# Shifted attention with scores by sums over partitions, and a second soft-routing pass with its accumulator in PSUM

### Which function is being tuned?

```python
# attention over 44 shifts, of which 16 different ones are below 256
scores = []
for off in OFFSETS:                       # (1 << j) * tau, j < 11, tau < 4
    ks_ = zeros_like(k) if off >= N else k if off == 0 else _shift(k, off)
    scores.append(einsum('bhnd,bhnd->bhn', q, ks_) * scale)
attn = softmax(stack(scores, -1) + pos_bias.T[None, :, None, :], axis=-1)
out = sum(attn[..., i:i+1] * _shift(v, off) for i, off in enumerate(OFFSETS) if off < N)
s = (gathered(out) * sigmoid(x @ w_gate + b_gate)) @ w_out + b_out

# soft routing: 64 experts with 32 slots each, 2048 tokens
logits = (einsum('tzd,ed->tze', x, phi_w) + phi_b).reshape(t, z, n, p)
D = softmax(logits, axis=3)               # over the slots of an expert: first pass
C = softmax(logits, axis=2)               # over the experts: second pass
X_tilde = clip(einsum('tznp,tzd->npd', D, x), -33000.0, 65000.0)
X_tilde = tanh((X_tilde - mean) * rsqrt(var + LN_EPS))
Y_tilde = einsum('npd,ndH->npH', X_tilde, expert_w) + expert_b[:, None, :]
Y = einsum('tznp,npH->tzH', C, Y_tilde)
```

### What does the change do?

Layer 0's q and k stay where they were made, features (head, 8 of them) on the partitions, and only v goes through memory. All 16 score rows are products on VectorE (the first on GpSimd) and are summed over the 8 partitions of a head by matmuls with a 0/1 matrix, four 32-column tiles of PE beside each other, which also puts (batch, head) on the partitions. The maximum is kept row by row. The factors of shared rows enter the biases as logarithms. In the second pass the whole accumulator of the values is in PSUM and VectorE adds all of it; GpSimd helps with the sums of every chunk and sums the score rows; the denominators are made on 64 columns (four experts' groups on 128 partitions), inverted there, and spread by matmuls. A logits bank is 512 columns instead of 1024, so there are 8 exponentials a chunk. Weights of layer 0 move to other places on chip.

```diff
-HELPED = (0, 1, 2, 3, 4, 7)
-PV_MADE = (0, 3, 2, 2, 3, 3, 3, 0)
-PV_ADDED = ((0, 0), (1, 1), (1, 1), (1, 1), (1, 2), (1, 2), (2, 2), (0, 0))
+PV_MADE = (1, 2, 2, 2, 3, 3, 3, 0)
+PV_ADDED = ((0, 1), (1, 1), (1, 1), (1, 1), (1, 2), (1, 2), (1, 2), (0, 0))
+ROWS_OF = (slice(0, 5), slice(5, NS))
+RECIP_AT = 5
+RING = 3
...
-                        for j in range(3):
...
-                            sp.dma_start(qkv_d[j].rearrange("h d b n -> (h d) (b n)"), src).then_inc(stored[j], 16)
+                        sp.wait_ge(qv_out, 2 * GROUPS)
+                        sp.dma_start(v_d.rearrange("h d b n -> (h d) (b n)"), vT).then_inc(stored_v, 16)
...
-                lgb = lambda n: lg[:, 2 * (n % 2):2 * (n % 2) + 2, :].rearrange("p b q -> p (b q)")
+                acc_all = banks[:, 2:6, :].rearrange("p b q -> p (b q)").rearrange("p (d n) -> p d n", d=HD)
+                lgb = lambda n: lg[:, 2 + n % 2, :]
...
+                        link(nc.gpsimd.memset(replicate[:, :, :], 0.0))
+                        for g in range(XPT):
+                            own = slice(g * SLOTS, (g + 1) * SLOTS)
+                            link(nc.gpsimd.tensor_copy(replicate[own, g, :], same_slot[own, :, :].rearrange("p g s -> p (g s)")))
...
-                        for n, s in enumerate(QK_POOL):
...
+                        nc.gpsimd.tensor_tensor(ring[0], q, kk, ALU.mult).then_inc(pool_prod, 1)
...
-                                nc.gpsimd.tensor_tensor(acc_low[:, :, off:], acc_low[:, :, off:], prod[:, k, HP:HD, off:], ALU.add).then_inc(pv_low, 1)
...
+                        def row_sum(step):
...
+                        for c in range(NC):
+                            half_sums(c, c % 2)
+                            row_sum(c - 1) if 1 <= c <= 4 else None
                             for t in range(sum(PV_MADE[:c]), sum(PV_MADE[:c + 1])):
                                 value_products(t, t % 2)
...
+                        nc.scalar.activation(W[:, :], W[:, :], ACT.Ln).then_inc(bias_logs, 1)
...
-                        nc.scalar.activation(sc[:, :, :], sc[:, :, :], ACT.Exp).then_inc(sc_exp, 1)
-                        act.wait_ge(sc_exp, 1)
-                        for s in SHARED:
-                            last = nc.scalar.activation(sc[:, s, :], sc[:, s, :], ACT.Copy, scale=W[:, s:s + 1])
+                        for n in range(2):
+                            exp_b(1, 1, range(4 * n, 4 * n + 4))
+                            act.wait_ge(sc_sub, n + 1)
+                            nc.scalar.activation(sc[:, ROWS_OF[n], :], sc[:, ROWS_OF[n], :], ACT.Exp).then_inc(sc_ready, 1)
...
+                        def score_max(s):
+
+                            dve.wait_ge(sum_out, s + 1)
+                            if s > 0:
+                                dve.wait_ge(m_ready, s)
+                            nc.vector.tensor_tensor(m, m if s > 0 else sc[:, NO, :], sc[:, s, :], ALU.max).then_inc(m_ready, 1)
...
+                        score_product(1)
+                        score_product(2)
...
+                        slot_maxima()
...
+                        for s in range(3, NO):
+                            score_product(s)
+                            score_max(s - 3)
+                            expert_outputs() if s == 8 else None
...
-                                nc.vector.tensor_tensor(acc_top[:, :, off:], acc_top[:, :, off:], prod[:, k, 0:HP, off:], ALU.add).then_inc(pv_add, 1)
+                                nc.vector.tensor_tensor(acc_all[:, :, off:], acc_all[:, :, off:], prod[:, k, :, off:], ALU.add).then_inc(pv_add, 1)
...
-                            nc.vector.reciprocal(inv_p, den_p).then_inc(inv_ready, 1)
+                            nc.vector.reciprocal(inv_c[:, k, :], den_c).then_inc(inv_c_ready, 1)
...
-                        link(nc.vector.tensor_reduce(den, sc[:, :, :].rearrange("p s n -> p n s"), AX.X, ALU.add))
...
-                                for d in range(HD):
-                                    last = nc.tensor.matmul(acc_p[:, 2 + i % 2, 0:w], ident[:, :], buf[:, d, 0:w], start=d == 0, stop=d == HD - 1)
+                                nc.tensor.matmul(acc_p[:, 2 + s % 2, 0:w], zero[:, :], rows[:, 0:w], start=True, stop=False, skip_group_check=True)
+                                for i in range(2):
+                                    for g in range(XPT):
+                                        last = nc.tensor.matmul(acc_p[g * SLOTS:(g + 1) * SLOTS, 2 + s % 2, 0:w], heads_of[i], ring[s % RING][:, 2 * g + i, 0:w],
+                                                                start=False, stop=i == 1, tile_position=(0, g * SLOTS), skip_group_check=True)
...
+                        def spread(c, k):
+
+                            pe.wait_ge(inv_c_ready, c + 1)
+                            pe.wait_ge(consts, 4)
+                            for g in range(XPT):
+                                last = nc.tensor.matmul(inv_p[:, g * QC:(g + 1) * QC], replicate[:, g, :], inv_c[:, k, :], start=True, stop=True)
+                            last.then_inc(inv_ready, 1)
...
+                        def chunk(c, k):
+                            denominators(c, k)
+                            logits_b(c + 1, 1 - k, range(2))
+                            spread(c, k)
+                            logits_b(c + 1, 1 - k, range(2, 8))
+                            outputs(c, k)
```

More of the change, by code:

```diff
@@ L320, in _ @@
                         link(nc.gpsimd.memset(rows[:, :], 0.0))
+                        link(nc.gpsimd.memset(sel[:, :, :], 0.0))
+                        for n in (0, 2):
+                            link(nc.gpsimd.memset(sel[:, n, :], 1.0))
+                            link(nc.gpsimd.affine_select(out=sel[:, n, :], in_=sel[:, n, :], compare_op=ALU.is_ge, fill=0.0,
+                                                         base=0, pattern=[[-HD, HEADS]], channel_multiplier=1))
+                            link(nc.gpsimd.affine_select(out=sel[:, n, :], in_=sel[:, n, :], compare_op=ALU.is_ge, fill=0.0,
+                                                         base=HD - 1, pattern=[[HD, HEADS]], channel_multiplier=-1))
                         def gather(j):
@@ L935, in layer1_block @@
                 bT = r("bT", [P, NT, P], BF16)
-                q, kk, vv = (r(n, [P, HD, SEQ]) for n in ("q", "k", "v"))
+                vv = r("v", [P, HD, SEQ])
+                q, kk = (qkT[:, j, :].rearrange("p (b n) -> p b n", b=BATCH) for j in range(2))
                 acc = q
-                m = xs[:, :, :].rearrange("p k d -> p (k d)")
+                m = r("m", [P, SEQ])[:, :]
+                heads_of = (sel[:, 0:2, :].rearrange("p c h -> p (c h)"), sel[:, 1:3, :].rearrange("p c h -> p (c h)"))
                 den = m
@@ L1015, in _ @@
                     def _(sp):
[L1016 to L1019, removed]
+                        sp.wait_ge(stored_v, 16)
+                        for b in range(BATCH):
+                            sp.dma_start(vv[b * HEADS:(b + 1) * HEADS, :, :], v_d[:, :, b, :]).then_inc(v_back, 16)
                         sp.dma_start(ew[:, :, :], a["expert_w"].rearrange("n d h -> d n h")).then_inc(ew_loaded, 16)
@@ L1095, in value_products @@
                                                     vv[:, :, 0:SEQ - off], ALU.mult).then_inc(pv_prod, 1)
-                            pool.wait_ge(pv_prod, t + 1)
-                            if t == 0:
-                                nc.gpsimd.tensor_copy(acc_low, prod[:, k, HP:HD, :]).then_inc(pv_low, 1)
-                            else:
-                                pool.wait_ge(pv_low, t)
-                                nc.gpsimd.tensor_tensor(acc_low[:, :, off:], acc_low[:, :, off:], prod[:, k, HP:HD, off:], ALU.add).then_inc(pv_low, 1)
[L1103 to L1111, removed]
+                        def row_sum(step):
+                            if step == 0:
+                                pool.wait_ge(sc_ready, 2)
+                                link(nc.gpsimd.tensor_tensor(row_sums, sc[:, 0:4, :], sc[:, 4:8, :], ALU.add))
+                            elif step < 3:
+                                link(nc.gpsimd.tensor_tensor(row_sums, row_sums, sc[:, 4 * step + 4:4 * step + 8, :], ALU.add))
+                            else:
+                                link(nc.gpsimd.tensor_tensor(row_sums[:, 0:2, :], row_sums[:, 0:2, :], row_sums[:, 2:4, :], ALU.add))
+                                link(nc.gpsimd.tensor_tensor(den, row_sums[:, 0, :], row_sums[:, 1, :], ALU.add))
+                                nc.gpsimd.tensor_tensor(den, den, sc[:, NO, :], ALU.add).then_inc(den_sum, 1)
+                        for c in range(NC):
+                            half_sums(c, c % 2)
+                            row_sum(c - 1) if 1 <= c <= 4 else None
                             for t in range(sum(PV_MADE[:c]), sum(PV_MADE[:c + 1])):
@@ L1149, in _ @@
                         all_halves(act, step)
-                        act.wait_ge(stored[1], 16)
```

(112 more changed lines are left out.)

193 lines of the change are left out of this document (72 added, 121 removed).

### Where does the old version spend its time?

How to read it: one execution, slowest core, us unless ns; L and a number is a source line. 1 busy time by engine, 2 the same in 40 slices (tenths; PEclk the granted TensorE clock), 3 DMA queues, 4 the chain that set the end, 5 groups by cost and what they waited for, 6 DMA issues and landing times.

```text
span 530.5 us, 8263 instructions
## 1 busy us (share of the span) xinstructions
PE 444.8 (84%) x2732; PEld 352.0 (66%) x2732; DVE 416.2 (78%) x672; ACT 237.0 (45%) x509; POOL 367.0 (69%) x239
## 2 busy tenths in 40 slices
PE   3949998987554769999999968989973999989895
PEld 2938988876433535455545427879963999979875
DVE  6584776624886389999999957995989877898995
ACT  1155566448732455666666645511560333213430
POOL 5327664617760168999999995940678999999920
PEclk9957999998886889999999999998987999999998
DMA  7822333312110399960000000000000000000042
GB/s 218 247 89 62 86 84 70 54 36 56 50 51 0 148 193 131 271 129 0 0 0 0 1 0 2 0 11 1 1 0 1 1 1 1 0 0 1 0 159 80
DMA packets 29190, 29.65 MB, mean 56 GB/s; under 512 B 3827, under 2 KB 24819, under 8 KB 28518
## 3 DMA queue, kind: packets, MB, share of 16 engines
q1 hardware_dynamic: 26886, 24.58, 19.0%
q0 software_dynamic: 2272, 4.66, 3.8%
HBM read 20.37 MB, written 8.86 MB: 55 GB/s over the span
## 4 chain that ended last, share of the span: by engine, by line
POOL 37%; DVE 11%; PE 9%; issue 6%; ACT 2%; POOLq 0%; DVEq 0%
POOL l_Z L1054 10%; POOL prod L1094 9%; POOL l_Z L1050 8%; POOL l_q L1101 5%; PE l_acc L1434 5%; DVE prod L1272 2%; DVE l_xs L1296 2%; PE l_acc L1521 1%; DVE sc L1278 1%; POOL l_ew L1084 1%; POOL sc L1106 1%; DVE xn L1272 1%; PE l_acc L1397 1%; ACT sc L1207 1%; POOL l_ew L1086 1%
## 5 line engine op out<-in xcount | busy, mean ns | idle before, releaser
L1397 PE MATMUL l_acc<-l_Z,l_xs 128*128 128x512 f32 x128 | 64.6, 628 | 7.1 <-POOL l_Z L1054 6.9
L1050 POOL TENSOR_TENSOR l_Z<-l_Z,l_am 128x1024 f32<-128x1024 f32 x32 | 61.2, 1913 | 5.9 <-DVE g_ffn L1237 5.3
L325 POOL DMA_INDIRECT l_xg<-l_x_d,l_source x39 | 37.7, 968 | 38.6 <-DVE l_source L739 17.4
L1094 POOL TENSOR_TENSOR prod<-sc,l_v 128x2048 f32<-128x2048 f32 (+15 forms) x16 | 60.0, 3752 | 5.1 <-ACT sc L1210 3.2
L1054 POOL TENSOR_TENSOR l_Z<-l_Z,l_sr 128x1024 f32<-128x1024 f32 x32 | 61.4, 1917 | 1.5 <-DVE l_sr L1243 1.5
L1465 PE MATMUL l_lg<-xhl,ph 128*128 128x256 f32 (+1 forms) x128 | 48.7, 380 | 0.0
L464 PE MATMUL l_lg<-l_xT,l_wj 128*128 128x128 f32 x312 | 44.4, 287 | 4.9 <-DVE l_fu L769 3.4
L464 PEld LDWEIGHTS l_lg<-l_xT,l_wj 128*128 128x128 f32 x312 | 39.2, 197 | 9.4 <-DVE l_wj L775 6.4
L1137 ACT ACTIVATE l_Z<-l_Z 128x1024 f32<-128x1024 f32 x32 | 33.9, 1060 | 24.9 <-POOL l_Z L1050 24.9
L1385 PE MATMUL l_lg<-ph,l_xth 128*128 128x512 f32 x64 | 43.4, 678 | 1.8 <-DVE g_ffn L1237 1.7
L1130 ACT ACTIVATE l_Z<-l_lg 128x1024 f32<-128x1024 f32 x32 | 32.7, 1023 | 24.9 <-PE l_lg L1388 24.9
(11 more groups left out here) (313 smaller groups left out, 1205.4 us busy)
## 6 DMA issues: line engine op xcount, KB each, us to landing
l_y_d<-l_yo SPq DMA_DIRECT2D x39, 64.0 KB, 1.5
a_qkv_d<-sc SPq DMA_DIRECT2D x2, 1024.0 KB, 4.8
x_res<-in_x SPq DMA_DIRECT2D x4, 256.0 KB, 3.8
sc<-in_gating SPq DMA_DIRECT2D x1, 1024.0 KB, 7.8
sc<-in_up SPq DMA_DIRECT2D x1, 1024.0 KB, 10.2
l_x_d<-xn SPq DMA_DIRECT2D x4, 256.0 KB, 6.2
prod<-in_phiT SPq DMA_DIRECT2D x1, 1024.0 KB, 4.9
a_qkv_d<-prod SPq DMA_DIRECT2D x1, 1024.0 KB, 8.7
```

Of the source, the lines that this page charges most:

```text
L1050: nc.gpsimd.tensor_tensor(zhalf(v), zhalf(v), over_slots(am, v), ALU.subtract).then_inc(zs, 1)
L1094: nc.gpsimd.tensor_tensor(prod[:, k, :, off:], sc[:, t:t + 1, off:].broadcast_to([P, HD, SEQ - off]), vv[:, :, 0:SEQ - off], ALU.mult).the ...
L1397: last = nc.tensor.matmul(acc_p[:, n, :], xs[:, k, :], Z[:, k, n * BANK:(n + 1) * BANK], start=False, stop=True, skip_group_check=True)
```

### How long did it take before?

| | before |
| --- | --- |
| time, median of 3 runs | 534.36 us (532.52 to 534.5) |
| busy share of the span, PE / DVE / ACT / POOL | 84% / 78% / 45% / 69% |
| first pass of layer 1 ends (last matmul of it) | 315.9 us |
| scores and expert outputs: 314 to 371 us, busy PE / DVE / POOL | 51.5 / 45.8 / 30.0 us |
| softmax of the scores, chunks 0 and 1: 371 to 411 us, busy PE / DVE / POOL | 28.1 / 36.8 / 29.9 us |
| 411 to 474 us, busy PE / DVE / POOL | 61.0 / 51.0 / 61.9 us |
| 474 to 509 us, busy PE / DVE / POOL | 32.8 / 32.0 / 32.8 us |
| first exponential of chunks 2, 3, 4, 5, 6, 7 starts | 412.17, 427.78, 443.56, 459.17, 477.96, 495.60 us |

### Did it help?

Faster: a run takes 2.7% less time than it did.

The changed kernel takes 519.66 us (median of 4 runs, 518.48 to 520.62) against 534.38 us before: a ratio of 0.9728 (95% interval 0.9709 to 0.9746), 14.7 us faster. Its profiled execution took 519.51 us, with a span of 517.8 us and a mean granted clock of 0.948.

What follows compares the result with a forecast made beforehand. The prediction took VectorE to bound the score stretch and PE the steady second-pass chunks. It summed 18.5 + 4 - 2.5 - 1 = 19 us won, and forecast 515 us, range 506 to 524.

Steps and rivals of the forecast that it cites:

- a score takes about 1 us: Layer 0's score matmuls on PE: eight matmuls of a score in column tiles take about 1 us instead of 3.56 us.
- VectorE becomes the limit: Score stretch after the first pass: VectorE needs about 42 us, of which 15 products take about 27 us.
- the last maximum comes at 362 us: End of the score stretch: the maximum is placed at 362 us instead of 380.
- the first two chunks no longer wait for the row sum and the factors: Start of the second pass: chunks no longer wait for the 7.77 us sum and the weights of shared rows.
- chunk 2's logits start 18.5 us sooner: Second pass: chunk 2's logits estimated at 392 us instead of 410.6, 18.5 us won.
- the steady chunks stay on PE at 0.5 us more each: Second pass: PE stays the limit; wider additions, helped sums and spreading matmuls cost about 0.5 us a chunk, 2.5 in all.
- the last ones gain 4 us: Second pass, chunks 5 and 6: they fall from about 18 to 16 us, 4 us won.
- The 1 us for the logarithm and the constants: Ahead of layer 1's first loop: the logarithm with its table and the constants may cost 1 us.
- The way to the other side: Slower case, chance 0.04: second-pass chunks take 20 us instead of 15.7, six give back 26 us, about 541 us.
- the likeliest case: Whole kernel: the predicted time of 515 us, with a chance of 0.92 of being faster.

### Why was the prediction right, and where its sum was off?

The main cause of the 14.7 us is that the scores and their maximum are done sooner: from the clipping behind the first pass to the last maximum it takes 45.7 us instead of 64.1. In the traces 9.8 us of that lie before the end of the last score's matmuls, and 8.7 us behind it, where one maximum over 17 rows (8.05 us) was replaced by maxima kept row by row.

For the first part there are runs. With the scores' matmuls alone put back to full width the kernel took 536.9 us, 17.2 more than the changed kernel. With the four reductions over features alone put back on VectorE it took 530.2 us (10.6 more), and with both 535.9 us, no more than with the matmuls alone. So at full width PE is the limit of that stretch and VectorE lies beside it, and with column tiles VectorE is the limit: column tiles without fewer reductions would have left 10.6 us behind. These costs hold for the changed kernel and can't be read as shares of the 14.7 us: the run at full width has all 16 scores on PE, where the kernel before had twelve, and the four take 12.5 us there. The second part, the single maximum, is read from the traces alone; no run put it back.

Point by point:

- The forecast that a score takes about 1 us, that VectorE becomes the limit and that the last maximum comes at 362 us was right: a score's matmuls took 1.05 us at 250 positions where they took 3.56 us, VectorE was busy 40.9 of the 45 us from 316 to 361, and the last maximum ended at 361.9 us. The estimate came from a line of the same stretch that already used 32-column tiles. The Trainium skill (TensorE: Matmul & The Clock Gate, Measured speedup vs the span model) gives a measured 2.38 times for three column tiles; the runs agree in kind, with 3.54 us at full width against 1.05 in four tiles, 3.4 times.
- The forecast that the first two chunks no longer wait for the row sum and the factors, and that chunk 2's logits start 18.5 us sooner, was right in size: 389.9 us instead of 408.7, 18.8 us (the 410.6 us that it starts from lies 2 us into those logits). The road from maximum to chunk 2 hardly shortened (28.6 to 28.1 us), since the logits of two chunks and the first outputs now fill it: before, they began 10.2 us ahead of the end of the maximum, now 1.4. Moving the row sum off VectorE was still needed: with its cost (the sum and 256 reciprocals, 9.5 us) put back there the kernel took 528.1 us, 8.4 more.
- The forecast that the steady chunks stay on PE at 0.5 us more each, and that the last ones gain 4 us, is the step that failed. From the start of one chunk's logits to the next's, chunks 2 to 4 took 17.3 to 17.6 us instead of 15.7 to 16.8, chunk 5 19.8 instead of 18.0 and chunk 6 17.1 instead of 18.5. From chunk 2 to chunk 7 the second pass lost 4.6 us where 1.5 were to be won. What was missed is the order. A chunk's reciprocals stand behind an addition that waits for GpSimd's product, GpSimd makes that product behind its half sums and row sums, and the half sums wait for exponentials behind the spreading matmul of the chunk before: a loop of 17.3 us through four engines. With the reciprocals put ahead of the addition, and nothing else changed, chunks 2 to 5 took 16.3 us each and chunk 6 17.7, chunk 2 to 7 took 82.9 us (1.7 less than before the change, the forecast 1.5), and the kernel 514.9 us. So the size of the added work was about right (0.6 us a chunk against 15.7), and the 4 us of chunks 5 and 6 were too many even without the loop: they took 34.0 us then and 36.4 before, 2.4 less.
- The end was not in the sum: chunk 7's logits to the last addition took 1.5 us more. In the traces 0.8 us of it lies where chunk 6's spreading matmuls now stand among chunk 7's logits, and 0.6 us behind, where a reciprocal and the spreading stand alone between the last denominators and the next outputs (495.35 to 496.97 us). This was read from the traces and not tried.
- The 1 us for the logarithm and the constants can't be told: the clipping started 0.3 us later than before, and in the edited kernels, whose code is the same up to there or nearly so, it started between 315.2 and 319.2 us.
- The way to the other side, additions into PSUM that suffer beside GpSimd and exponentials that stall PE, did not come about. Beside GpSimd's products an addition took 2.27 us for 2024 elements a partition and 2.25 for 2000, as long as VectorE's score products without GpSimd, and PE waited 0.4 us in all for exponentials ahead of logits. Before, a product of 2000 elements with both inputs in SBUF took 6.15 us beside GpSimd's, and 2.23 us now. The Trainium skill (SBUF — State Buffer, Who interferes with whom) says that a VectorE instruction with two SBUF inputs contends with a GpSimd one that reads SBUF, and one with at most one does not; these durations agree.

The time, 519.7 us, lies inside the range (506 to 524) and 4.7 us above the likeliest case. The loop explains that difference: taking it away measured 514.9 us, beside the 515 forecast. That the two agree to 0.1 us is partly luck: the sum had nothing for the end (1.5 us more) and 4 us for chunks 5 and 6 (2.4), but it also charged the steady chunks with 2.5 us, where chunks 2 to 4 took 0.7 more.

### What carries over to other kernels?

Where two engines fill a stretch side by side, work out what each needs alone: relieving one gains only up to the other. When the old work is put back into a new kernel to price it, check that it is as much work as before, or the price isn't a share of the gain. A forecast for a pipelined loop needs more than the busy time of each engine in a turn: follow one turn through every wait, and put what releases the next engine (here one instruction of 0.56 us, 64 reciprocals in each partition) ahead of work that waits for a slower one. Work moved off one engine onto another, as the row sums were moved to GpSimd, can lengthen the loop that passes through that engine: with them behind the products, chunks 2 to 5 took 16.3 to 16.7 us each, and the wait came back in chunk 6.

### What did the runs show of the hardware?

Three things were not expected. In the changed kernel's score stretch PE has less to do, and the clock granted to it falls. The view by stretches (us, then busy time and instructions of PE, PE's weight loads, VectorE, ACT and GpSimd, granted clock, DMA share and GB/s):

```profile
316.00:349.00 33.00, 23.49 (x346) 15.77 (x345) 29.11 (x30) 16.29 (x63) 5.97 (x2) 0.87 0.02 6
349.00:357.00 8.00, 7.14 (x64) 2.81 (x68) 8.00 (x9) 1.33 (x3) 0.00 (x0) 0.50 0.00 0
```

From 349 to 357 us it is 0.50, the level of 1.2 GHz, after PE had been busy 23.49 of 33 us with waits for VectorE in between, the last of 3.50 us just before 349.44. In the kernel before, PE was busy 30.69 of the same 33 us, and the clock was 1.00 in both stretches. A score's matmuls took 1.78 us at 232 positions in the slow stretch, where 240 took 1.02 us just before it. It cost nothing there, since VectorE was busy for all of the 8 us: an engine that is no longer the limit can slow down unnoticed.

The second is the reciprocal: one instruction took 0.56 us for 64 elements a partition and 1.75 for 256. From these two durations I estimate 6.2 ns an element and 0.16 us that is fixed.

The third is in the kernel before, where VectorE and GpSimd both multiplied q and k. VectorE, then GpSimd:

```profile
337.07 2.22 DVE L1272 TENSOR_TENSOR xn<-l_q,l_k 128x1952 f32<-128x1952 f32 x1 [1.00 <-PE l_acc L1434]
339.21 6.15 DVE L1272 TENSOR_TENSOR prod<-l_q,l_k 128x2000 f32<-128x2000 f32 x1
```

```profile
337.20 6.06 POOL L1071 TENSOR_TENSOR g_ffn<-l_q,l_k 128x1856 f32<-128x1856 f32 x1
343.22 5.50 POOL L1071 TENSOR_TENSOR prod<-l_q,l_k 128x1536 f32<-128x1536 f32 x1
```

GpSimd's product starts 0.13 us behind VectorE's first and ends at 343.26, and VectorE's second ends 2.1 us behind that. They look as if they ran one after the other, each waiting for the other's whole instruction: the product of 1984 elements that GpSimd made just before, at 332.84 us with only a reduction on VectorE beside it, took 4.40 us, so this one, of 1856, lasts about one VectorE product longer than its size asks for. This reading rests on durations alone. How much of the 18.4 us of the stretch came from VectorE no longer sharing it with GpSimd's products was not measured by itself. The trace gives an estimate of the most that VectorE's delays cost PE there: between 322.8 and 370.1 us PE waited for VectorE once, for 3.06 us before the score at 358.84, whose matmuls then took 4.76 us for 208 positions where they took 3.00 with PE back to back (in the changed kernel at full width), 4.8 us together.
